# A two-layer graph network: counts kept for 70 groups instead of 75, and 15 addresses loaded at once

## The chip, the core and the metric

One core of one Trainium2 chip runs the whole program. The metric is device time in microseconds for one execution, the median over several runs; a profile of one execution stands beside it. The engines are TensorE (PE; PEld is its weight load), VectorE (DVE), ScalarE (ACT), GpSimd (POOL) and SyncE (SP). Each has a sequencer of its own (DVEq is VectorE's): it reads the engine's instructions in order, does register work, waits and branches itself, and hands the rest to the engine.

## The reference

3125 nodes have 32 features each; 53125 edges are sorted by target node.

```
h = relu(layernorm(x));  x = x + L0(h);  h = relu(layernorm(x));  x = x + L1(h)
L0: w = relu(edge_feat @ W1 + b1) @ W2 + b2          # 256 weights per edge
    message of an edge = products of h[src], edge_sh and w (8 scalars, 8 vectors)
    sum of the messages per target node, plus h times small fixed weights
L1: conv(a) = (sum of a[src] per target / degree) @ Wl + b + a @ Wr
    L1(h) = conv2(relu(conv1(h)))
```

So there are three sums over edges: of messages (phase 0), and of plain node rows in conv1 (phase 1) and conv2 (phase 2). In the last, the product with Wl is done first, so that 32 columns are summed.

## The kernel before

**Tiles.** The edges stand in 85 groups of 5 tiles of 125 edges. As they are sorted by target, the targets of one group lie in a short window of nodes; a group's sums go into `acc` (features x nodes) at the window's first node. That address depends on the data: it is loaded from memory into a register of VectorE's sequencer, checked against its limits, and used as the start of the addition. In phase 0 a group has one window of 48 nodes. In phases 1 and 2 a group has three (`QS`: tiles 0 and 1, tiles 2 and 3, tile 4; 20, 20 and 12 wide), so five groups, a unit, have 15 additions (`ADDS`).

**Phase 0**, `over_groups`: groups 0 to 7 are written out, a loop of four groups per pass follows, and the rest is written out again. GpSimd gathers `h[src]` (five indirect DMAs a group), ScalarE and TensorE make the weights, VectorE multiplies (lines 1062 to 1068), sums the products (1079) and adds the window of the group two back (1035). For the first `KEPT` = 75 groups it does more: `edge_hots` (1103, 1105) builds two comparisons per tile, TensorE multiplies them into counts (source block against window column, line 801), and ScalarE keeps these as bytes in `adjacency` (630).

**Phases 1 and 2** sum the node rows twice more. For kept groups there is no gather: the node features are split into three bf16 parts (`parts`, lines 1159 to 1162: a copy, a difference, a copy, a difference, 800 elements each), the bytes of a unit are widened to bf16 in five pieces (ScalarE four, line 681; VectorE the middle one, `widen`, line 1168), and 25 matmuls (858) multiply them into one of three PSUM banks. VectorE adds the 15 windows of the unit to `acc`. For the ten groups not kept, a batch, the rows are gathered from DRAM (50 indirect DMAs of GpSimd, line 515), VectorE compares (1220), TensorE sums (874) in two halves of five groups, and VectorE adds those 15 windows per half.

**The order**, `over_units`: units 0 to 2 are written out, units 3 to 11 are a loop of three units per pass, then come on VectorE the batch with both halves and units 12 to 14. TensorE too does the batch ahead of unit 12; ScalarE copies the next batch's indices after unit 12. VectorE widens unit u+1 at the start of unit u. `add_windows` (1171 to 1186) takes five groups in turn: one load of three addresses (1175), then three additions (1185), each waiting for the one before by a semaphore, as windows overlap. A `count` of the semaphore that isn't fixed at build time is computed in a register (1183).

**Around it.** After phase 1, TensorE turns `h` (`turn_h(1)`, seven banks by `TURN_BANKS[1]`, waits by `turn_needs`), `acc` is scaled by the inverse degrees, and conv1's products follow. After phase 2 the sums are turned back and added to `x`.

Of the kernel before, what the change touches and what calls it, by code (L numbers as in the profile page):

```python
# [30 lines left out]
GROUP = 5  # L31
# [14 lines left out]
NQ = len(QS)  # L46
# [7 lines left out]
UNIT = 5  # L54
UNITS = 15
KEPT = UNITS * UNIT
# [36 lines left out]
def gnn(nc, x_in, src_in, dst_tiles_in, dst_groups_in, ef_t_in, sh_in, w1_in, b1_in, w2_in, si0_in, si1_in,  # L93
        sage1_in, sage1_b_in, sage2_in, sage2_b_in, const_in, columns_in, out):
    ctx = ExitStack()
    with ctx:
# [198 lines left out]
        batch_src_ready = [sem(f"batch_src_ready{ph}") for ph in (1, 2)]  # L295
        batch_in = [[sem(f"batch_in{ph}{k}") for k in range(BATCH // 2)] for ph in (1, 2)]
        batch_hot_ready = [sem(f"batch_hot_ready{ph}") for ph in (1, 2)]
# [89 lines left out]
        def over_units(eng, unit, middle, before=BEFORE):  # L387


            for u in range(BANKS):  # L390
                unit(u, u, False)
            with eng.Fori(1, BEFORE // BANKS) as r:
                for c in range(BANKS):
                    unit(eng.snap(r * BANKS + c), c, True)
            for u in range(BEFORE, UNITS):
                if u == before:
                    middle()
                unit(u, u % BANKS, True)

        def of_block(t, b):  # L400
# [50 lines left out]
        def _(pool):  # L451
# [48 lines left out]
            for ph in (1, 2):  # L500
# [7 lines left out]
                def gather_batch(v, nb, ph=ph):  # L508

                    pool.wait_ge(batch_src_ready[ph - 1], nb)  # L510
                    pool.wait_ge(batch_free[ph - 1], nb)
                    pool.wait_ge(table_in[ph], 16)
                    pool.nop(nofuse=True)
                    for t in range(BATCH_TILES):
                        pool.indirect_dma_start(  # L515
                            out=batch_rows[:, t // GROUP, t % GROUP, :], out_offset=None, in_=tables[ph],
                            in_offset=bass.IndirectOffsetOnAxis(ap=batch_src[:, t:t + 1], axis=0),
                        ).then_inc(batch_in[ph - 1][t // (2 * GROUP)], 16)

# [3 lines left out]
        def _(act):  # L523
# [151 lines left out]
            for ph in (1, 2):  # L675
# [48 lines left out]
        def _(pe):  # L724
# [25 lines left out]

            turn_needs = {5: ADDS, 6: 2 * ADDS}
            turn_h(0)
# [12 lines left out]
            for ph in range(3):  # L765
# [81 lines left out]
                else:  # L847
                    def apply(u, c, again, ph=ph):

                        if again:  # L850
                            pe.wait_ge(sums_added[ph - 1], u * ADDS - (BANKS - 1) * ADDS)
                        for p in range(PIECES):
                            if p == 2:
                                pe.wait_ge(dve_pieces[ph - 1], u + 1)
                            else:
                                pe.wait_ge(act_pieces[ph - 1], u * (PIECES - 1) + (p + 1 if p < 2 else p))
# [7 lines left out]
                    def sum_batch(v, nb, ph=ph):  # L864

                        pe.wait_ge(batch_hot_ready[ph - 1], nb)
                        for g in range(BATCH):
                            if g % 2 == 0:
                                pe.wait_ge(batch_in[ph - 1][g // 2], nb * (2 * GROUP * 16))
                            if g % UNIT == 0:  # L870
                                pe.wait_ge(batch_added[ph - 1], nb * HALVES)
                            for tiles, off, w in QS:
# [4 lines left out]
                            if g % UNIT == UNIT - 1:  # L877
                                last.then_inc(batch_summed[ph - 1], 1)
                        pe.wait_ge(batch_summed[ph - 1], nb * HALVES + 1)
                        pe.nop(nofuse=True).then_inc(batch_free[ph - 1], 1)  # L880

                    pe.nop(nofuse=True).then_inc(batch_summed[ph - 1], 1)
# [22 lines left out]
        def _(dve):  # L905
# [221 lines left out]
            for ph in range(3):  # L1127
                if ph == 0:
# [13 lines left out]
                    for k in range(BLOCKS // TURNED):  # L1142
                        a, z = k * TURNED, (k + 1) * TURNED
                        dve.wait_ge(sums_turned[0], k + 1)
                        got = psum[:TILE, k, 0:TURNED * ROWS].rearrange("p (b r) -> p b r", r=ROWS)
                        scalars = x[:, a:z, 0:MUL]
                        vectors = x[:, a:z, MUL:FEAT].rearrange("p b (o m) -> p b m o", m=3)
                        for s_row, v_row in ((0, 3 * MUL), (2 * MUL, SUMS)):
                            vec.tensor_tensor(scalars, scalars, got[:, :, s_row:s_row + MUL], ALU.add)
                            done(vec.tensor_tensor(vectors, vectors, got[:, :, v_row:v_row + 3 * MUL]  # L1150
                                                   .rearrange("p b (m o) -> p b m o", m=3), ALU.add))
                        vec.tensor_scalar(degree[:, a:z], got[:, :, DEG], 1.0, None, ALU.max)
                    layernorm_relu(1, xc, sq)
                    vec.reciprocal(inv[:, :], degree[:, :]).then_inc(inv_ready, 1)
                else:
                    top, mid, lowest = (parts[:, :, k * FEAT:(k + 1) * FEAT] for k in range(PARTS))
                    vec.memset(parts[:, :, ROWS:128], 0.0)
                    dve.wait_ge(h_ready[1] if ph == 1 else y_ready, 1)
# [11 lines left out]

                    def add_windows(windows, rows, row, g0, sem_of, before, after=None, ph=ph):


                        for g in range(UNIT):
                            _, at = nc.values_load_multi_w_load_instructions(  # L1175
                                row[0:1, bass.ds((g0 + g) * NQ, NQ)], engines=(mybir.EngineType.DVE,), min_val=0,
                                max_val=NODES)
                            for q, (tiles, off, w) in enumerate(QS):
                                m = g * NQ + q
                                if after is not None and m == 0:  # L1180
                                    dve.wait_ge(*after)
                                elif before is not None or m:
                                    dve.wait_ge(sem_of[ph - 1], (0 if before is None else before) + m)
                                to = acc[0:rows, bass.ds(at[q], w)]
                                vec.tensor_tensor(to, to, windows[0:rows, g, off:off + w], ALU.add  # L1185
                                                  ).then_inc(sem_of[ph - 1], 1)

# [11 lines left out]

                    def unit(u, c, again, ph=ph, widen=widen, add_windows=add_windows):  # L1200

                        known = isinstance(u, int)
                        if not (known and u == UNITS - 1):
                            widen(u + 1, True)
                        dve.wait_ge(applied[ph - 1], u * PIECES + PIECES)
                        if known and u == BEFORE:
                            add_windows(applied_ps[c], ROWS, q_row0, u * UNIT, late_added, None,
                                        (batch_sums[ph - 1], batch_adds))
                        elif known and u > BEFORE:
                            add_windows(applied_ps[c], ROWS, q_row0, u * UNIT, late_added, (u - BEFORE) * ADDS)  # L1210
                        elif known and u == 0:
                            add_windows(applied_ps[c], ROWS, q_row0, 0, sums_added, None)
                        else:
                            add_windows(applied_ps[c], ROWS, q_row0, u * UNIT, sums_added, u * ADDS)

                    def batch(v, nb, ph=ph, add_windows=add_windows):

# [28 lines left out]

                    over_units(dve, unit, lambda batch=batch, move=move: over_batches(dve, n_pass, batch, move))
                    dve.wait_ge(late_added[ph - 1], (UNITS - BEFORE) * ADDS)
# [67 lines left out]
```

## Time and profile before

| | us |
|---|---|
| median of 3 runs | 1228.71 (1228.27 to 1229.39) |
| the profiled execution | 1229.46, its span 1227.2 |
| VectorE busy | 798.3 (65%) |
| TensorE, its weight load | 683.4 (56%), 423.9 |
| ScalarE, GpSimd busy | 553.9 (45%), 517.2 (42%) |

Times in the views are microseconds from the start of the span unless marked ns. "Busy" counts engine work alone: register work, waits and branches of a sequencer are not in it. "x3" in a timeline merges three instructions that follow each other, and the time beside it runs from the first's start to the last's end. "Idle ... <-issue" is idle time that ended with nothing that the profile shows as a releaser. The chain follows the work that ended last back in time.

### The profile page before, as it was taken

How to read it: one execution, taken by the hardware profiler on the slowest of the kernel's cores; microseconds unless marked ns; L12 is line 12 of the kernel's file. 1: busy time of each engine (PE TensorE's matmuls, PEld its weight loads, DVE VectorE, ACT ScalarE, POOL GpSimd, SP SyncE). 2: the span in 40 equal slices, each digit the busy share in tenths (PEclk: the TensorE clock that was granted, in tenths of full speed). 3: DMA queues.
4: the chain of work that ended last, by engine and by line, in shares of the span. 5: the costliest groups of instructions: out<-in, count | busy, mean ns of one | idle time of the engine just before them, and what ended most of it. 6: DMA issues, size and time to landing. Idle time of an engine off the chain costs nothing.

```text
span 1227.2 us, 19579 instructions
## 1 busy us (share of the span) xinstructions
PE 683.4 (56%) x3836; PEld 423.9 (35%) x3837; DVE 798.3 (65%) x2217; ACT 553.9 (45%) x1486; POOL 517.2 (42%) x565
## 2 busy tenths in 40 slices
PE   2676777777777777777768443432314733231322
PEld 1533444444444444444435432221312622121311
DVE  6299999999999999999998843223223433222133
ACT  3266666666666666666665253342113533332200
POOL 3376666666666666666776057200000375000000
PEclk9589888888888888888887666665566666665665
DMA  2111111111111111111111020000000000000000
GB/s 91 21 24 23 22 21 21 21 21 21 21 21 21 21 21 21 21 21 21 23 26 21 1 63 13 5 0 1 1 1 0 17 14 11 1 1 0 1 1 13
DMA packets 27953, 21.21 MB, mean 17 GB/s; under 512 B 12490, under 2 KB 26965, under 8 KB 27800
## 3 DMA queue, kind: packets, MB, share of 16 engines
q0 software_dynamic: 16800, 8.64, 4.6%
q1 hardware_dynamic: 9724, 10.17, 3.4%
q10 hardware_dynamic: 1372, 1.82, 0.5%
q14 instruction: 42, 0.34, 0.1%
q8 instruction: 15, 0.25, 0.1%
HBM read 18.96 MB, written 1.61 MB: 17 GB/s over the span
## 4 chain that ended last, share of the span: by engine, by line
DVE 42%; DVEq 26%; issue 24%; PE 6%; DMA 1%; SPq 0%; ACT 0%; ACTq 0%
DVEq L1175 18%; DVE prod L1068 7%; DVE acc L1185 7%; DVE column_hot L1105 6%; DVE row_hot L1103 4%; DVE prod L1065 3%; DVE msg L1079 3%; DVEq L1185 2%; DVE prod L1062 2%; DVEq L1030 2%; DVE dprod L1042 1%; DVE msg L1090 1%; DVE z_d L1048 1%; PE psum L858 1%; PE psum L895 1%
## 5 line engine op out<-in xcount | busy, mean ns | idle before, releaser
L490 POOL DMA_INDIRECT gath<-table,src_slot x425 | 411.5, 968 | 254.5 <-ACT src_slot L561 124.9
L1185 DVE TENSOR_TENSOR acc<-acc,psum 96x20 f32 (+3 forms) x510 | 85.9, 168 | 322.1 <-issue 264.9
L858 PE MATMUL psum<-piece,parts 125*128 125x260 bf16 x750 | 142.3, 374 | 251.8 <-DVE piece L1168 230.5
L681 ACT CAST piece<-adjacency 128x1300 bf16 (+1 forms) x120 | 144.3, 1271 | 227.5 <-PE psum L858 227.5
L630 ACT CAST adjacency<-psum 128x500 f32 (+3 forms) x225 | 116.9, 519 | 201.8 <-PE psum L801 199.4
L858 PEld LDWEIGHTS psum<-piece,parts 125*128 125x128 bf16 x750 | 96.3, 132 | 296.7 <-DVE piece L1168 237.9
L1079 DVE TENSOR_REDUCE msg<-prod 125x240 f32<-125x1920 f32 x85 | 182.1, 2143 | 1.0
L788 PE MATMUL psum<-w,hid 64*125 64x256 f32 x850 | 171.2, 429 | 0.0
L801 PE MATMUL psum<-column_hot,row_hot 125*128 125x500 bf16 (+1 forms) x375 | 137.4, 438 | 44.1 <-DVE column_hot L1105 42.9
L786 PE MATMUL psum<-bias_rows,bias_ones 64*125 64x256 bf16 x425 | 88.3, 344 | 112.9 <-DVE prod L1068 112.9
L1105 DVE TENSOR_SCALAR column_hot<-columns,key 125x500 bf16<-125x500 int16 (+1 forms) x375 | 128.3, 342 | 0.0
L515 POOL DMA_INDIRECT batch_rows<-table,batch_src x100 | 94.4, 944 | 61.5 <-DVEq L1192 31.6
L620 ACT ACTIVATE z_v<-gath,sh_all 125x24 f32<-125x24 f32 x425 | 112.9, 308 | 2.0 <-DVE prod L1068 2.0
L786 PEld LDWEIGHTS psum<-bias_rows,bias_ones 64*125 64x125 bf16 x425 | 39.8, 153 | 201.3 <-DVE prod L1068 144.4
L592 ACT ACTIVATE distance<-const,dst_rel 125x48 f32<-125x48 f32 x425 | 104.0, 322 | 0.0
L814 PEld LDWEIGHTS psum<-hot,msg 125*96 125x96 f32 x850 | 99.7, 193 | 8.5 <-DVE msg L1090 5.2
L814 PE MATMUL psum<-hot,msg 125*96 125x48 f32 x850 | 99.5, 272 | 4.9 <-DVE msg L1090 4.9
L1068 DVE TENSOR_TENSOR prod<-psum,z_v 125x960 f32<-125x960 f32 x85 | 97.3, 1145 | 0.0
L772 PE MATMUL psum<-ef,w 128*128 128x375 f32 x170 | 95.0, 650 | 1.4 <-ACT hid L587 1.4
L1103 DVE TENSOR_SCALAR row_hot<-columns,src_p 125x128 bf16<-125x128 int16 x375 | 95.3, 254 | 0.0
L788 PEld LDWEIGHTS psum<-w,hid 64*125 64x125 f32 x850 | 91.9, 226 | 9.5 <-issue 4.8
L506 POOL MEMSET acc<- 96x3173 f32 x2 | 5.5, 2740 | 182.4 <-PE psum L891 176.3
(139 smaller groups left out, 644.6 us busy)
## 6 DMA issues: line engine op xcount, KB each, us to landing
gath<-table,src_slot POOLq DMA_INDIRECT x425, 2.4
ef<-in_ef_t_dram SPq DMA_DIRECT2D x85, 46.9 KB
ef<-in_ef_t_dram SPq DMA_DIRECT2D x85, 31.2 KB
batch_rows<-table,batch_src POOLq DMA_INDIRECT x100, 2.4
table<-h ACTq DMA_DIRECT2D x3, 390.6 KB
inv_deg<-inv_row SPq DMA_DIRECT2D x1, 1171.9 KB, 7.4
sh_all<-in_sh_dram SPq DMA_DIRECT2D x1, 830.1 KB
x<-in_x_dram SPq DMA_DIRECT2D x1, 390.6 KB
```

Source lines behind the costliest of these rows:

```text
L490: pool.indirect_dma_start(out=gath[r][:, t, :], out_offset=None, in_=tables[0], in_offset=bass.IndirectOffsetOnAxis(ap=src_slot[r][:, t:t ...
L681: nc.scalar.copy(piece[p][:, :, :], adjacency[:, bass.ds(u * UNIT, UNIT), p * PIECE * CW: (p + 1) * PIECE * CW]).then_inc(act_pieces[ph - ...
L788: last = nc.tensor.matmul(weights_ps[s][:, t, :], hid[s][half:half + HID0, at * TILE:(at + 1) * TILE], w2[half:half + HID0, :], start=Fals ...
L801: last = nc.tensor.matmul(counts_ps[:, 0:BLOCKS * w], row_hot[s][:, t, :], column_hot[s][:, t, 0:BLOCKS * w], start=(t == tiles[0]), stop= ...
L814: last = nc.tensor.matmul(window_ps, msg[s][:, t, :], hot[r][:, t, :], start=(t == 0), stop=(t == GROUP - 1))
L858: last = nc.tensor.matmul(applied_ps[c], parts[:, p * PIECE + b, :], piece[p][0:TILE, :, b * CW:(b + 1) * CW], start=(p == 0 and b == 0), ...
L1068: vec.tensor_tensor(prod[:, :, 3:6, :, :].rearrange("p t m o i -> p t (m o i)"), w[:, :, 128:192].rearrange("p t (m n) -> p t m n", m=1).t ...
L1079: vec.tensor_reduce(msg[s][:, :, 0:SUMS].rearrange("p t (c o) -> p t c o", c=PATHS), prod[:, :, :, :, :], AX_X, ALU.add).then_inc(products ...
L1103: vec.tensor_scalar(row_hot[s][:, t, :], columns[:TILE, 0:128], src_p[:, bass.ds(i * GROUP + t, 1)], None, ALU.is_equal)
L1105: last = vec.tensor_scalar(column_hot[s][:, t, 0:BLOCKS * w], columns[:TILE, 0:BLOCKS * w], key_of[:, bass.ds(i * GROUP + t, 1)], None, AL ...
L1175: _, at = nc.values_load_multi_w_load_instructions(row[0:1, bass.ds((g0 + g) * NQ, NQ)], engines=(mybir.EngineType.DVE,), min_val=0, max_v ...
L1185: vec.tensor_tensor(to, to, windows[0:rows, g, off:off + w], ALU.add).then_inc(sem_of[ph - 1], 1)
```

## The change

`UNITS` goes from 15 to 14. What follows from it by the constants: `KEPT` is 70, `BATCH` 15 groups (75 gathers a phase), `HALVES` 3, and the loop of phase 0 makes one pass of four groups less, which are written out instead. The batch's PSUM banks are 3 to 5, so `TURN_BANKS[1]` is reordered and a turn waits for the first late addition (bank 2) and the last one (bank 1). The gathers signal one semaphore per half.

The 15 addresses of a unit or half are loaded by one call ahead of the wait for the unit's sums. The split into parts goes in five pieces, each with its own count, and TensorE's first unit waits for them one by one. TensorE does unit 12 ahead of the batch, VectorE widens unit 13 ahead of it, and ScalarE's copy of indices comes after all units. The fill of the parts' padding and the reciprocal of the degrees stand ahead of the layer norm.

```diff
-UNITS = 15
+UNITS = 14
-        TURN_BANKS = [[0, 1, 2, 3, 4, 5, 6], [5, 6, 7, 3, 4, 0, 1]]
+        TURN_BANKS = [[0, 1, 2, 3, 4, 5, 6], [6, 7, 2, 3, 4, 0, 1]]
...
-                over_units(act, unit, lambda copy_next=copy_next: over_batches(act, n_pass, copy_next), BEFORE + 1)
+                over_units(act, unit, lambda copy_next=copy_next: over_batches(act, n_pass, copy_next), BEFORE + 2)
...
-            turn_needs = {5: ADDS, 6: 2 * ADDS}
+            turn_needs = {2: 1, 5: ADDS, 6: 2 * ADDS}
...
+                            if not again and c == 0:
+                                pe.wait_ge(parts_ready[ph - 1], p + 1)
...
-                            if g % 2 == 0:
-                                pe.wait_ge(batch_in[ph - 1][g // 2], nb * (2 * GROUP * 16))
                             if g % UNIT == 0:
+                                pe.wait_ge(batch_in[ph - 1][g // UNIT], nb * (UNIT * GROUP * 16))
...
-                    pe.wait_ge(parts_ready[ph - 1], 1)
-                    over_units(pe, apply, lambda sum_batch=sum_batch: over_batches(pe, n_pass, sum_batch))
+                    over_units(pe, apply, lambda sum_batch=sum_batch: over_batches(pe, n_pass, sum_batch), BEFORE + 1)
...
-                        vec.tensor_scalar(degree[:, a:z], got[:, :, DEG], 1.0, None, ALU.max)
+                    vec.memset(parts[:, :, ROWS:128], 0.0)
+                    vec.reciprocal(inv[:, :], degree[:, :]).then_inc(inv_ready, 1)
                     layernorm_relu(1, xc, sq)
-                    vec.reciprocal(inv[:, :], degree[:, :]).then_inc(inv_ready, 1)
+                    dve.wait_ge(h_ready[1], 1)
                 else:
...
-                    done(vec.tensor_copy(top, h[:, :, :]))
-                    done(vec.tensor_tensor(xc[:, :, :], h[:, :, :], top, ALU.subtract))
-                    done(vec.tensor_copy(mid, xc[:, :, :]))
-                    vec.tensor_tensor(lowest, xc[:, :, :], mid, ALU.subtract).then_inc(parts_ready[ph - 1], 1)
+                    for p in range(PIECES):
+                        a, z = p * PIECE, (p + 1) * PIECE
+                        done(vec.tensor_copy(top[:, a:z, :], h[:, a:z, :]))
+                        done(vec.tensor_tensor(xc[:, a:z, :], h[:, a:z, :], top[:, a:z, :], ALU.subtract))
+                        done(vec.tensor_copy(mid[:, a:z, :], xc[:, a:z, :]))
+                        vec.tensor_tensor(lowest[:, a:z, :], xc[:, a:z, :], mid[:, a:z, :], ALU.subtract
+                                          ).then_inc(parts_ready[ph - 1], 1)
...
-                        for g in range(UNIT):
-                            _, at = nc.values_load_multi_w_load_instructions(
-                                row[0:1, bass.ds((g0 + g) * NQ, NQ)], engines=(mybir.EngineType.DVE,), min_val=0,
-                                max_val=NODES)
+                    def places(row, g0):
+
+                        _, at = nc.values_load_multi_w_load_instructions(
+                            row[0:1, bass.ds(g0 * NQ, ADDS)], engines=(mybir.EngineType.DVE,), min_val=0,
+                            max_val=NODES)
+                        return at
...
+                        for m in range(ADDS):
+                            g, (tiles, off, w) = m // NQ, QS[m % NQ]
+                            if before is not None:
+                                dve.wait_ge(sem_of[ph - 1], before + m)
+                            elif m:
+                                dve.wait_ge(sem_of[ph - 1], m)
+                            to = acc[0:rows, bass.ds(at[m], w)]
+                            vec.tensor_tensor(to, to, windows[0:rows, g, off:off + w], ALU.add
+                                              ).then_inc(sem_of[ph - 1], 1)
...
-                        if not (known and u == UNITS - 1):
+                        if not (known and u in (BEFORE, UNITS - 1)):
                             widen(u + 1, True)
+                        at = places(q_row0, u * UNIT)
                         dve.wait_ge(applied[ph - 1], u * PIECES + PIECES)
...
+                            at = places(q_row, v * BATCH + k * UNIT)
                             dve.wait_ge(batch_summed[ph - 1], nb * HALVES + k)
-                            add_windows(batch_ps[k], FEAT, q_row, v * BATCH + k * UNIT, batch_sums, before)
+                            add_windows(batch_ps[k], FEAT, at, batch_sums, before)
...
+                    def middle(batch=batch, move=move, widen=widen):
+
+                        widen(BEFORE + 1, True)
+                        over_batches(dve, n_pass, batch, move)
```

## Rows read from the trace of the kernel before

**Rows 1.** the page's chain that ended last: shares of the span by engine

```profile
DVE 42%; DVEq 26%; issue 24%; PE 6%; DMA 1%; SPq 0%; ACT 0%; ACTq 0%
```

**Rows 2.** lines 1175, 1030: engine, operation, count, ns min/median/max, first and last start

```profile
L1175 DVEq TENSOR_LOAD <-q_row x170: 739/745/766, 716.1 to 1210.7; - x170
...
L1030 DVEq TENSOR_LOAD <-base_row x85: 300/306/318, 71.4 to 688.6; - x85
```

**Rows 3.** chain from 727.5 to 742.5, unit 1: start us, us, what

```profile
733.07 0.16 DVE acc L1185
...
733.87 0.19 DVEq L1175
...
734.15 0.19 DVEq L1175
...
734.82 0.18 DVE acc L1185
```

**Rows 4.** timeline 868 to 946: start, us, engine, line, op, operands, count, [idle before]

```profile
871.17 0.78 DVE L1185 TENSOR_TENSOR acc<-acc,psum 96x20 f32 x3 [1.77 <-issue]
874.86 1.19 DVE L1220 TENSOR_TENSOR batch_hot<-const,rel 125x800 f32<-125x800 f32 x2 [2.91 <-issue]
...
876.27 5.50 PE L874 MATMUL psum<-batch_hot,batch_rows 125*32 125x20 f32 x100 [25.56 <-DVE batch_hot L1220]
881.10 0.74 DVE L1185 TENSOR_TENSOR acc<-acc,psum 32x20 f32 x3 [5.06 <-issue]
...
894.07 0.75 DVE L1185 TENSOR_TENSOR acc<-acc,psum 32x20 f32 x3 [2.06 <-issue]
...
904.57 0.75 DVE L1185 TENSOR_TENSOR acc<-acc,psum 32x20 f32 x3 [1.78 <-issue]
...
908.83 0.78 DVE L1185 TENSOR_TENSOR acc<-acc,psum 96x20 f32 x3 [0.37 <-issue]
...
942.64 0.78 DVE L1185 TENSOR_TENSOR acc<-acc,psum 96x20 f32 x3 [1.59 <-issue]
```

**Rows 5.** the chain of waits from 755 to 770, unit 3, in the loop

```profile
757.91 0.11 DVE acc L1185
...
759.86 0.18 DVE acc L1185
```

**Rows 6.** the chain over the whole span: products of groups 55, 67, 75, 84

```profile
479.68 1.06 DVE prod L1068
...
571.67 1.06 DVE prod L1068
...
631.58 1.08 DVE prod L1068
...
685.21 1.08 DVE prod L1068
```

**Rows 7.** timeline of VectorE around the loop over units, phase 1, then phase 2

```profile
751.47 0.78 DVE L1185 TENSOR_TENSOR acc<-acc,psum 96x20 f32 x3 [1.59 <-issue]
...
1011.11 0.78 DVE L1185 TENSOR_TENSOR acc<-acc,psum 96x20 f32 x3 [1.59 <-issue]
...
1055.32 1.51 DVE L1168 CAST piece<-adjacency 128x1300 bf16 x1 [3.01 <-issue]
...
1141.55 0.78 DVE L1185 TENSOR_TENSOR acc<-acc,psum 96x20 f32 x3 [2.13 <-issue]
```

**Rows 8.** timeline: the split of 800 elements, and an operation of 160

```profile
706.39 0.93 DVE L1159 CAST parts<-h 125x800 bf16<-125x800 f32 x1
...
1221.08 0.33 DVE L1277 TENSOR_TENSOR h<-x,h 125x160 f32<-125x160 f32 x1
```

**Rows 9.** groups of instructions from 690 to 1227: busy us, mean ns, idle before

```profile
L515 POOL DMA_INDIRECT batch_rows<-table,batch_src x100 | 94.4, 944 | 61.5 <-DVEq L1192 31.6 <-issue 29.9
```

**Rows 10.** DMA queues from 752 to 792, then 1050 to 1062: packets, MB, share

```profile
q14 instruction: 2, 0.02, 0.1%
...
q14 instruction: 4, 0.03, 1.0%
```

More of the change, by code:

```diff
@@ L295, in gnn @@
         batch_src_ready = [sem(f"batch_src_ready{ph}") for ph in (1, 2)]
-        batch_in = [[sem(f"batch_in{ph}{k}") for k in range(BATCH // 2)] for ph in (1, 2)]
+        batch_in = [[sem(f"batch_in{ph}{k}") for k in range(HALVES)] for ph in (1, 2)]
         batch_hot_ready = [sem(f"batch_hot_ready{ph}") for ph in (1, 2)]
@@ L398, in over_units @@
                 unit(u, u % BANKS, True)
+            if before == UNITS:
+                middle()
         def of_block(t, b):
@@ L517, in gather_batch @@
                             in_offset=bass.IndirectOffsetOnAxis(ap=batch_src[:, t:t + 1], axis=0),
-                        ).then_inc(batch_in[ph - 1][t // (2 * GROUP)], 16)
+                        ).then_inc(batch_in[ph - 1][t // (UNIT * GROUP)], 16)
                 over_batches(pool, n_pass, gather_batch)
@@ L1145, in _ @@
                         got = psum[:TILE, k, 0:TURNED * ROWS].rearrange("p (b r) -> p b r", r=ROWS)
+                        vec.tensor_scalar(degree[:, a:z], got[:, :, DEG], 1.0, None, ALU.max)
                         scalars = x[:, a:z, 0:MUL]
@@ L1151, in _ @@
                                                    .rearrange("p b (m o) -> p b m o", m=3), ALU.add))
-                        vec.tensor_scalar(degree[:, a:z], got[:, :, DEG], 1.0, None, ALU.max)
+                    vec.memset(parts[:, :, ROWS:128], 0.0)
+                    vec.reciprocal(inv[:, :], degree[:, :]).then_inc(inv_ready, 1)
                     layernorm_relu(1, xc, sq)
-                    vec.reciprocal(inv[:, :], degree[:, :]).then_inc(inv_ready, 1)
+                    dve.wait_ge(h_ready[1], 1)
                 else:
                     top, mid, lowest = (parts[:, :, k * FEAT:(k + 1) * FEAT] for k in range(PARTS))
-                    vec.memset(parts[:, :, ROWS:128], 0.0)
-                    dve.wait_ge(h_ready[1] if ph == 1 else y_ready, 1)
-                    done(vec.tensor_copy(top, h[:, :, :]))
-                    done(vec.tensor_tensor(xc[:, :, :], h[:, :, :], top, ALU.subtract))
-                    done(vec.tensor_copy(mid, xc[:, :, :]))
-                    vec.tensor_tensor(lowest, xc[:, :, :], mid, ALU.subtract).then_inc(parts_ready[ph - 1], 1)
+                    if ph == 2:
+                        dve.wait_ge(y_ready, 1)
+                    for p in range(PIECES):
[5 more added lines that the diff above has]
+                                          ).then_inc(parts_ready[ph - 1], 1)
                     def widen(u, again, ph=ph):
@@ L1169, in widen, with add_windows @@
                                                                       3 * PIECE * CW]).then_inc(dve_pieces[ph - 1], 1)
-                    def add_windows(windows, rows, row, g0, sem_of, before, after=None, ph=ph):
-                        for g in range(UNIT):
-                            _, at = nc.values_load_multi_w_load_instructions(
-                                row[0:1, bass.ds((g0 + g) * NQ, NQ)], engines=(mybir.EngineType.DVE,), min_val=0,
-                                max_val=NODES)
[L1178 to L1186, printed above, removed]
+                    def places(row, g0):
[3 more added lines that the diff above has]
+                        return at
+                    def add_windows(windows, rows, at, sem_of, before, ph=ph):
+                        for m in range(ADDS):
[7 more added lines that the diff above has]
+                                              ).then_inc(sem_of[ph - 1], 1)
                     dve.wait_ge(counts_kept, n_pass * (KEPT * NQ))
@@ L1198, in _, with unit, batch @@
                     batch_adds = dve.snap(n_pass * (BATCHES * HALVES * ADDS))
-                    def unit(u, c, again, ph=ph, widen=widen, add_windows=add_windows):
+                    def unit(u, c, again, ph=ph, widen=widen, add_windows=add_windows, places=places):
                         known = isinstance(u, int)
-                        if not (known and u == UNITS - 1):
+                        if not (known and u in (BEFORE, UNITS - 1)):
                             widen(u + 1, True)
+                        at = places(q_row0, u * UNIT)
                         dve.wait_ge(applied[ph - 1], u * PIECES + PIECES)
                         if known and u == BEFORE:
-                            add_windows(applied_ps[c], ROWS, q_row0, u * UNIT, late_added, None,
-                                        (batch_sums[ph - 1], batch_adds))
+                            dve.wait_ge(batch_sums[ph - 1], batch_adds)
+                            add_windows(applied_ps[c], ROWS, at, late_added, None)
                         elif known and u > BEFORE:
-                            add_windows(applied_ps[c], ROWS, q_row0, u * UNIT, late_added, (u - BEFORE) * ADDS)
+                            add_windows(applied_ps[c], ROWS, at, late_added, (u - BEFORE) * ADDS)
                         elif known and u == 0:
-                            add_windows(applied_ps[c], ROWS, q_row0, 0, sums_added, None)
+                            add_windows(applied_ps[c], ROWS, at, sums_added, None)
                         else:
-                            add_windows(applied_ps[c], ROWS, q_row0, u * UNIT, sums_added, u * ADDS)
-                    def batch(v, nb, ph=ph, add_windows=add_windows):
+                            add_windows(applied_ps[c], ROWS, at, sums_added, u * ADDS)
+                    def batch(v, nb, ph=ph, add_windows=add_windows, places=places):
                         dve.wait_ge(batch_free[ph - 1], nb)
@@ L1245, in move @@
                         dve.wait_ge(moved[ph - 1], j * 5 + 5)
-                    over_units(dve, unit, lambda batch=batch, move=move: over_batches(dve, n_pass, batch, move))
+                    def middle(batch=batch, move=move, widen=widen):
+                        widen(BEFORE + 1, True)
+                        over_batches(dve, n_pass, batch, move)
+                    over_units(dve, unit, middle)
                     dve.wait_ge(late_added[ph - 1], (UNITS - BEFORE) * ADDS)
```

4 lines of the change are left out of this document (2 added, 2 removed).

## The prediction, made before the changed kernel was run

> **What bounds the kernel now.** Read the chain of waits first. VectorE and its sequencer (DVE, DVEq) with "issue" make up 92% of it [rows 1]: the kernel runs as fast as VectorE's stream. Over half of that is not arithmetic (DVEq 26%, issue 24%, DVE itself 42%). The sequencer fetches an address into a register, checks it, and only then hands out the small addition that uses it. So the next view is the line of those fetches: 170 loads of three addresses at 745 ns, beside 85 loads of one address at 306 ns on another line [rows 2]. Then the chain inside one unit: from the last addition of one group to the first of the next is 733.07 to 734.82, 1.75 us, in which VectorE adds nothing [rows 3]. Inside a group the additions follow each other at 0.305 us (three take 0.78 [rows 4], one 0.17 to 0.18). In the loop over units the same gap is 757.91 to 759.86, 1.95 us, as the row's address and the semaphore counts are computed at run time [rows 5]. The front loop over edge groups is bound by VectorE too, and is cheaper in the last ten groups, whose counts are not kept [rows 6].
>
> **Loading 15 addresses at once.** From one address to three the load grows by (745 - 306) / 2 = 0.22 us per address [rows 2]; the check behind it costs 0.28 per address (733.87 to 734.15 [rows 3]). Both are paid 15 times per unit whether in one go or in five; only what is fixed in a gap can go, 1.75 - 3 x 0.50 = 0.25 us, or 1.95 - 1.50 = 0.45 in the loop. On the other side, where a gap stood, two additions now follow at 0.305. So:
> - unit outside the loop: before 5 x 1.75 + 10 x 0.305 = 11.80; after (0.25 + 15 x 0.50) + 14 x 0.305 = 7.75 + 4.27 = 12.02, a loss of 0.2.
> - unit in the loop: before 5 x 1.95 + 3.05 = 12.80; after 7.95 + 4.27 = 12.22, a gain of 0.58.
>
> A load of 15 is in no row. Its bounds are 0.745 (as long as one of three) and 15 x 0.306 = 4.59 (each address a load by itself); I take the line through the two rows, 0.306 + 14 x 0.22 = 3.38, as both lie on the same engine and differ in nothing else. Over 34 such loads (14 + 3 a phase, two phases) the ends lie 34 x 2.64 = 90 us below and 34 x 1.21 = 41 above. The Trainium skill, Runtime: NRT & Kernel Launch, section "Instruction fetch mechanics", gives about 200 ns per register "even for bulk", for loads from HBM: against the name of the change it says that loading in bulk spares little, and by it, as an estimate, the load takes 3.0 us and the sum below falls by 13. The rows, from on-chip memory, say 220 and are used.
>
> Nine units per phase are in the loop: -9 x 0.58 = -5.2. Units 1 and 2 lie outside: +0.4. The widening copy (1.5 us [rows 7]) stands ahead of the load, and runs on the engine while the sequencer loads; that cover grows from 1.7 to 7.7 us. TensorE and ScalarE, which wait for VectorE's piece, wait as before.
>
> **The stretch after the loop.** Before, from the last addition of unit 11 (871.17 + 0.61 = 871.78) to the last of unit 14 (942.64 + 0.61 = 943.25): 71.5 us for two batch halves and three units [rows 4]. After, it is three halves and two units. The first comparison starts at 874.86 as now; unit 13's copy runs under the three short loads ahead of it, in the 2.91 us idle there. The addresses follow some 0.4 later and no longer wait for the sums: first addition at 875.3 + 7.9 = 883.2 (now 881.10). The sums of half 0 are ready: comparisons 1.19 x 1.5 to 876.7, and 5.50 / 2 on TensorE to 879.5, 3.7 us ahead. A half is 14 x 0.295 = 4.1. The gap between halves, 2.06 + 0.16 = 2.22 in the row of 894.07, grows by 12 x 0.50 to 8.2; the one to unit 12, 905.16 to 908.83, from 3.7 to 9.7. So 883.2 + 4.1 + 2 x (8.2 + 4.1) + 9.7 + 4.3 + (7.75 + 4.27) = 937.9, 5.3 earlier. In the stretch now about 1.0 us is small stalls (each of half 1 and the units 12 and 14 is 0.3 to 0.4 longer than its gaps and additions make it); I leave them as they are: -4.3 a phase.
>
> The unit 12 that TensorE now computes ahead of the batch needs banks free since unit 9. One more transpose waits for the very last addition; its copy lies beside VectorE's first scaling, and I take 0.1 for both ends of that.
>
> **Start of each phase.** The four 800-element operations (0.93 to 0.99 each) become twenty of 160, some 0.33 each by the row of that size [rows 8], with 0.03 between: 6.6 instead of 3.9 us. TensorE may start 2.5 us earlier, yet needs VectorE's copy, which comes 2.7 later. But the first unit's 7.75 us of addresses no longer stand behind its product; before, 1.75 did. Both shift its additions by about the same: 0, between -3 and +3. The fill and the reciprocal that move ahead of the layer norm stay on the same engine's path.
>
> **The front loop.** A looped kept group takes (571.67 - 479.68) / 12 = 7.67, one written out (631.58 - 571.67) / 8 = 7.49, one not kept (685.21 - 631.58) / 9 = 5.96 [rows 6]. Five groups change from kept to not kept: -5 x 1.53 = -7.6; four more are written out: -4 x 0.18 = -0.7. Sum -8.3. The 25 gathers that this adds per phase, (944 + 300) ns each on GpSimd [rows 9], make 75 x 1.25 = 94 us; begun at some 713, after the split from 706.39 [rows 8], they land before 810, 60 us ahead of the batch. This cover is not near its end.
>
> **The loop's way back.** From the last addition of unit 2 to that of unit 11 phase 1 takes 752.08 to 871.78 = 119.7, phase 2 1011.72 to 1142.16 = 130.4, with the same instructions [rows 4, 7]. The 10.7 us stand behind the branch: at 1055.32 the engine had idled 3.01 for nothing but issue, and four instruction packets of 8 KB landed in those 12 us [rows 10]. By the code a pass issues about 270 VectorE instructions: 15 groups, each with the operation for its row, a load, two instructions per address to check it, and three per addition (its count, its address, itself), 17 in all, and some 14 around them. After, 12 loads and 12 row addresses fewer: about 245. The first pass of phase 1 brought two packets [rows 10], so one holds some 130, and 270 reach over three packets or four, by where the pass begins; 245 never reach over four. I take it that three stay and four don't, and that phase 2 gets phase 1's time: -10.7.
>
> **Sum.** Front -8.3; phase 1: -5.2 + 0.4 - 4.3 + 0.1 = -9.0; phase 2 -9.1 without the branch, and -10.7 with it gone: -37.1. The profiled execution took 1229.46 (its span 1227.2 and 2.3 around it), 0.75 above the median 1228.71. 1229.46 - 37.1 = 1192; against the median 1191.6. I say 1192.
>
> **Rivals.**
> 1. Each address is a trip by itself (slower). Load 4.59, +41: 1233, more with gaps between the trips. It decides from 3.38 + 37.1 / 34 = 4.47 us a load. For it: nothing shows that one instruction takes 15. Against: three cost 2.4 times one, not 3. Chance 0.08, a quarter of it near no change.
> 2. The load costs as much for 15 as for 3: 1192 - 90 = 1102; VectorE would still be last, at 9.4 a unit. Against: the two rows' slope. Chance 0.04.
> 3. The way back still misses. In phase 2 alone: 1192 + 10.7 = 1203; in both phases 1213. For it: both loops now lie elsewhere, and the 245 is a count from the code's form. The Trainium skill, same page and section, has two blocks of 16 KiB, fetched in sequence, and a branch out of them waits for a fetch; a pass over a block's border would then pay in both phases, the 1213. The trace differs: packets of 8 KB, and phase 1 pays nothing. Chance 0.14, a third of it for both.
> 4. The gain leaks off VectorE's path: gathers of 5 x 1.25 = 6.2 per group bind the not-kept groups (15 x 0.3 = 4 us), and both phase starts lose 2.7: 1192 + 10 = 1202. Against: ten such groups run at 5.96 now. Chance 0.10.
>
> Forecast: 0.64, its own range 1184 to 1200. The range 1177 to 1213 takes in rivals 3 and 4 and a load longer or shorter by 0.4 us (a slope off by 0.03 per address); it leaves out 1 and 2 and some of the tails. A measurement tells 0.2%, 2.5 us, from no change: faster 0.92, same 0.02, slower 0.06.
>
> **What would show it.** 34 loads near 3.4 us on the line of the fetches, and after each fifteen additions 0.305 apart; near 4.6 or 0.75, the sum falls. Loop units at 12.7 instead of 13.3 in both phases, no 3 us of issue behind the branch, and no instruction packets in the later passes of either phase. Last additions of the phases 4 us nearer to unit 11's. Groups 70 to 74 at 5.96. A wait of TensorE's batch on gathers, or of the first unit's additions on the split, would be the steps I set at nothing.

## The result and the profile after

The changed kernel took 1170.04 us (median of four runs, 1169.63 to 1170.44), the kernel before 1228.71: a ratio of 0.9522 [0.9503 to 0.9541]. A fourth run of the kernel before took 1301.11 us, in the chip's slower state, and is not compared. The prediction was 1192, with a range of 1177 to 1213. The direction was right, the gain was 59 us where 37 were forecast, and the time lies 7 us under the range.

The chain that ended last, shares of the span by engine, on the page of the changed kernel (it answers [rows 1]):

```profile
DVE 45%; issue 25%; DVEq 22%; PE 6%; DMA 1%; SPq 0%; ACT 0%; ACTq 0%
```

VectorE's stream is still the bound. Of it the sequencer's share (DVEq) fell most, from 26% to 22% of a shorter span. The line that fetches addresses says how (operation, count, ns min/median/max, first and last start; it answers [rows 2]):

```profile
L1180 DVEq FUSED_REGOPS  x534: 64/183/198, 708.8 to 1149.8; - x178
...
L1180 DVEq TENSOR_LOAD <-q_row x34: 1533/3389/3405, 707.2 to 1142.1; - x34
```

The median of 3389 ns is the predicted 3.38 us almost to the digit. The minimum, less than half of it, is no term of the prediction. In the order of issue, ns:

```
phase 1, units 0-11:  1571 3394 3396 3394 1559 3389 3398 3391 1550 3383 3382 3389
         batch halves 0-2:  3395 1556 3390      units 12, 13:  1548 3403
phase 2, units 0-11:  1534 3401 3401 3399 1555 3387 3405 3382 1533 3395 3386 3382
         batch halves 0-2:  3394 1551 3389      units 12, 13:  1556 3403
```

Ten loads are short (1.53 to 1.57), 24 are long, and they stand at the same places in both phases: units 0, 4, 8 and 12, and the second batch half. A unit's addresses begin 15 words of 4 bytes behind the last unit's, at byte 60u; that is a multiple of 16 for u = 0, 4, 8, 12, and of the three halves it holds for the second alone (byte 960 of its row). A multiple of 8 is not enough (unit 2, byte 120, is long), and one of 32 isn't needed (unit 4, byte 240, is short). In VectorE's timeline (start us, us, engine, line, operation, operands, count, [idle before]) the difference is what stands ahead of each fifteen additions, here units 2 to 5 of phase 1:

```profile
737.83 4.38 DVE L1195 TENSOR_TENSOR acc<-acc,psum 96x20 f32 x15 [6.58 <-issue]
742.38 1.51 DVE L1175 CAST piece<-adjacency 128x1300 bf16 x1 [0.17 <-issue]
750.40 4.09 DVE L1195 TENSOR_TENSOR acc<-acc,psum 96x20 f32 x14 [6.51 <-issue]
...
761.23 4.38 DVE L1195 TENSOR_TENSOR acc<-acc,psum 96x20 f32 x15 [4.62 <-PE psum L862]
...
773.64 0.48 DVE L1195 TENSOR_TENSOR acc<-acc,psum 96x20 f32 x2 [6.45 <-PE psum L862]
```

From the first addition of one unit to that of the next: 12.57 us to unit 3, 10.83 to unit 4 (the short load), 12.41 to unit 5. The idle time ahead of unit 4 is 4.62 instead of some 6.5. The releaser named there is a product of TensorE; yet the sequencer's last check of an address in this unit starts at 760.9, 0.3 ahead of the additions at 761.23, and so the sequencer came last here too (fetch line from 755 to 762, operation, count, ns, first and last start):

```profile
L1180 DVEq SEQ_ASSERT  x15: 23/23/23, 757.0 to 760.9; - x15
L1180 DVEq TENSOR_LOAD <-q_row x1: 1559/1559/1559, 755.2 to 755.2; - x1
```

The front loop is read from its products, in the chain over the whole span (groups 67, 70, 75 and 84; it answers [rows 6]):

```profile
571.13 1.06 DVE prod L1070
...
593.64 1.08 DVE prod L1070
...
623.62 1.08 DVE prod L1070
...
676.98 1.08 DVE prod L1070
```

(593.64 - 571.13) / 3 = 7.50 for a kept group that is written out; (676.98 - 593.64) / 14 = 5.95 for one not kept, groups 70 to 74 among them. The front loop's last product now comes 8.2 us earlier. The loop over units ends at these rows, unit 11 of phase 1 and phase 2 (timeline of VectorE; it answers [rows 4, 7]):

```profile
848.33 3.77 DVE L1195 TENSOR_TENSOR acc<-acc,psum 96x12 f32 x13 [0.23 <-DVE acc L1195]
...
1089.59 2.27 DVE L1195 TENSOR_TENSOR acc<-acc,psum 96x20 f32 x8 [0.25 <-DVE acc L1195]
```

The ends, 852.10 and 1091.86 less the unit 2 ends in front of them (742.21 and 981.71), make 109.9 and 110.15: both phases alike now, where 119.7 and 130.4 stood. From 1018 to 1092, the later passes of phase 2, one instruction packet landed; from 780 to 852, those of phase 1, none.

### The profile page after: what moved, and what is told of

Its sections match the earlier page's. It is cut to its first block, busy times and chain, and to the rows that moved or that the text cites. A ratio compares the mean times of both kernels' runs of the same rounds, so it can differ in the third digit from the quotient of the medians.

```text
span 1168.7 us, 19276 instructions
## 1 busy us (share of the span) xinstructions
PE 681.9 (58%) x3861; PEld 424.2 (36%) x3862; DVE 788.6 (67%) x2196; ACT 536.0 (46%) x1463; POOL 565.2 (48%) x612
## 4 chain that ended last, share of the span: by engine, by line
DVE 45%; issue 25%; DVEq 22%; PE 6%; DMA 1%; SPq 0%; ACT 0%; ACTq 0%
DVEq L1180 15%; DVE prod L1070 8%; DVE acc L1195 8%; DVE column_hot L1107 6%; DVE row_hot L1105 4%; DVE prod L1067 3%; DVE msg L1081 3%; DVEq L1195 2%; DVE prod L1064 2%; PE psum L862 2%; DVEq L1032 2%; DVE dprod L1044 1%; DVE z_d L1050 1%; DVE msg L1092 1%; PE psum L897 1%
## 5 line engine op out<-in xcount | busy, mean ns | idle before, releaser
L683 ACT CAST piece<-adjacency 128x1300 bf16 (+1 forms) x112 | 134.5, 1271 | 169.8 <-PE psum L862 169.8
L632 ACT CAST adjacency<-psum 128x500 f32 (+3 forms) x210 | 109.0, 519 | 189.7 <-PE psum L803 188.9
L517 POOL DMA_INDIRECT batch_rows<-table,batch_src x150 | 141.6, 944 | 81.0 <-issue 45.1
L862 PEld LDWEIGHTS psum<-piece,parts 125*128 125x128 bf16 x700 | 93.4, 137 | 222.0 <-DVE piece L1175 159.7
L790 PE MATMUL psum<-w,hid 64*125 64x256 f32 x850 | 168.3, 420 | 0.0
L803 PE MATMUL psum<-column_hot,row_hot 125*128 125x500 bf16 (+1 forms) x350 | 128.3, 438 | 38.2 <-DVE column_hot L1107 37.8
L1107 DVE TENSOR_SCALAR column_hot<-columns,key 125x500 bf16<-125x500 int16 (+1 forms) x350 | 120.4, 344 | 0.0
L816 PEld LDWEIGHTS psum<-hot,msg 125*96 125x96 f32 x850 | 99.9, 194 | 10.7 <-issue 5.6
L790 PEld LDWEIGHTS psum<-w,hid 64*125 64x125 f32 x850 | 89.5, 217 | 9.0 <-issue 3.5
L1105 DVE TENSOR_SCALAR row_hot<-columns,src_p 125x128 bf16<-125x128 int16 x350 | 91.2, 260 | 0.0
L589 ACT ACTIVATE hid<-psum,b 128x375 f32<-128x375 f32 x85 | 48.2, 567 | 59.2 <-PE psum L774 34.3
```

What stands on the lines that cost most here:

```text
L517: pool.indirect_dma_start(out=batch_rows[:, t // GROUP, t % GROUP, :], out_offset=None, in_=tables[ph], in_offset=bass.IndirectOffsetOnAxi ...
L683: nc.scalar.copy(piece[p][:, :, :], adjacency[:, bass.ds(u * UNIT, UNIT), p * PIECE * CW: (p + 1) * PIECE * CW]).then_inc(act_pieces[ph - ...
L790: last = nc.tensor.matmul(weights_ps[s][:, t, :], hid[s][half:half + HID0, at * TILE:(at + 1) * TILE], w2[half:half + HID0, :], start=Fals ...
L816: last = nc.tensor.matmul(window_ps, msg[s][:, t, :], hot[r][:, t, :], start=(t == 0), stop=(t == GROUP - 1))
L862: last = nc.tensor.matmul(applied_ps[c], parts[:, p * PIECE + b, :], piece[p][0:TILE, :, b * CW:(b + 1) * CW], start=(p == 0 and b == 0), ...
L1105: vec.tensor_scalar(row_hot[s][:, t, :], columns[:TILE, 0:128], src_p[:, bass.ds(i * GROUP + t, 1)], None, ALU.is_equal)
```

## Experiments

**Is it where a load begins?** If the start of the 15 words decides, padding each unit's addresses to 16 words makes all 34 loads short; if it is the order (the first load, every fourth), it does nothing. A second kernel moves the unit's table by one word, which should move the short loads to units 1, 5, 9 and 13.

```diff
+STRIDE = 16
...
-                            row[0:1, bass.ds(g0 * NQ, ADDS)], engines=(mybir.EngineType.DVE,), min_val=0,
+                            row[0:1, bass.ds(g0 * STRIDE, ADDS)], engines=(mybir.EngineType.DVE,), min_val=0,
...
-                        at = places(q_row0, u * UNIT)
+                        at = places(q_row0, u)
```

This is the first kernel's edit, cut short: the two tables are also written 16 words a unit.

> The changed kernel with the addresses of each unit of five groups laid out 16 words apart instead of 15, so that each of the 34 loads begins at a multiple of 64 bytes. Theory (a load of 15 is short where it begins at a multiple of 16 bytes, units 0, 4, 8, 12 and one half of the batch in the changed kernel): all 34 loads take 1.53 to 1.57 us, none 3.39; 24 x 1.84 = 44 us less, about 1126. Rival 1 (every fourth load is short by the order in which they are issued, or by where the instruction lies): again 10 short and 24 long, 1170. Rival 2 (a load is short when something else is idle): no fixed pattern, between the two.

> The changed kernel with the addresses of the units moved by one word (4 bytes) in memory, nothing else. Theory (16 bytes): units 1, 5, 9 and 13 have the short load, units 0, 4, 8 and 12 the long one, in both phases; the halves keep theirs; the time stays at 1170. Rival (order of issue or place of the instruction): units 0, 4, 8 and 12 stay short.

The padded kernel took 1125.7 us, ratio 0.9166 [0.9151 to 0.9181], 44 less than the change. Its fetch line:

```profile
L1182 DVEq TENSOR_LOAD <-q_row x34: 1534/1546/1575, 706.3 to 1098.0; - x34
```

All 34 are short, and 24 x 1.84 = 44.2 is what the time fell by. The moved table took 1169.74 (a single run), as the change did, with as many short loads in other places:

```
phase 1, units 0-11:  3397 1567 3389 3395 3395 1549 3397 3383 3384 1550 3382 3383
         batch halves 0-2:  3394 1556 3391      units 12, 13:  3396 1565
```

Units 1, 5, 9 and 13 are short, in phase 2 too; the halves, whose table wasn't moved, are as before. The start of the load decides, and a multiple of 16 bytes is what makes it short. The order, as a cause, falls.

**What is the one load worth, and what the rest?** Two kernels take the change apart: the changed kernel with each unit's 15 addresses fetched by five loads of three, all ahead of its additions; and the kernel before (75 kept, its old order) with one load of 15.

```diff
-                        _, at = nc.values_load_multi_w_load_instructions(
-                            row[0:1, bass.ds(g0 * NQ, ADDS)], engines=(mybir.EngineType.DVE,), min_val=0,
-                            max_val=NODES)
+                        at = []
+                        for g in range(UNIT):
+                            at += nc.values_load_multi_w_load_instructions(
+                                row[0:1, bass.ds((g0 + g) * NQ, NQ)], engines=(mybir.EngineType.DVE,), min_val=0,
+                                max_val=NODES)[1]
```

> The changed kernel with one part undone: the 15 addresses of a unit are loaded by five loads of three, all ahead of the unit's additions. Theory (the 18 us that the prediction missed are the ten short loads; the rest is fixed parts of the gaps): each set takes 5 x 0.745 and its gaps, 3.9; ten sets lose 2.3 to 2.7 and 24 lose 0.5 to 0.9: some +43, and the loop's pass is near 270 instructions again, so that it pays 10 more per phase where it begins badly: 1213 or 1224. Rival (the gain lies in the order around the batch and in the counts, the loads are hidden): under 1185.

> The kernel before with one part of the change alone: the 15 addresses of a unit or half in one load, behind the wait as before; 75 groups kept, 15 units, batch of ten. Theory: 10 of 34 loads are short again (units 0, 4, 8, 12 and half 0), -18; loop units -0.6 each, -11; the pass is 24 instructions shorter and phase 2 loses its 10.7: about 1189. By the prediction's terms without short loads 1207. Rival (the load in one go is worth nothing without the new order): 1225 to 1229.

The first took 1216.64, ratio 0.9908 [0.9892 to 0.9925], 46.6 over the change; the second 1186.16, ratio 0.9655 [0.9639 to 0.9671]. Their fetch lines, in that order:

```profile
L1182 DVEq TENSOR_LOAD <-q_row x170: 737/746/767, 706.2 to 1193.0; - x170
```

```profile
L1174 DVEq TENSOR_LOAD <-q_row x34: 1542/3386/3406, 715.4 to 1158.1; - x34
```

A unit's five loads cost 5 x 0.746 = 3.73, and what lies between them, against 3.39 or 1.55; of the two times expected, 1213 and 1224, the first is met within 4 us. The second came within 3 us of the 1189 expected. So of the 59 us some 42 come with the one load alone (1186.16 against the 1228.55 beside it), which counts phase 2's branch too, and 16 with the rest: 70 kept groups and the new order.

The first kernel shows one thing more. Its pass of the loop over units issues 269 VectorE instructions, as in the kernel before (the change has 245), and yet its units 3 to 11 take 122.2 us in phase 1 and 122.4 in phase 2: neither phase pays the 10.7 us.

**Does the way back depend on where the loop lies?** The prediction held that phase 2's 10.7 us go because a pass becomes shorter. A rival is the place alone. To tell them apart, the kernel before got extra instructions on VectorE ahead of phase 1's loop, which move both loops and leave a pass as long as it was. A first pair put empty instructions there.

```diff
+for _ in range(16 if ph == 1 else 0):      # 32 in the second
+    dve.nop(nofuse=True)
```

> The kernel before with 16 empty instructions on VectorE's sequencer ahead of phase 1's loop over units, nothing else: all that follows lies 16 instructions later in its stream. Theory (the 10.7 us of phase 2 are instructions fetched again behind the branch, which depends on where the pass of 269 begins): the phases change places, phase 1 takes 130 from unit 2 to unit 11 and phase 2 120; the whole within 1 us of 1229. Rival (something in phase 2 itself, such as its data or transfers): phase 1 stays at 120 and phase 2 at 130.

> The same with 32 empty instructions. Theory: neither phase's pass now reaches over four packets; both take 120, and the kernel before gets 10.7 us faster less the 32 instructions (1 to 2 us): 1219 to 1220. Rival (phase 2 itself): 1230.

1228.47 and 1228.43 (ratio 1.0001 [0.9991 to 1.0011]): nothing, and nothing learnt, as empty instructions without a wait or an increment did not reach the program: both traces hold 19580 instructions, the kernel before 19579. A second pair gave each of them an increment of an unused semaphore (19595 and 19611 instructions).

```diff
+    dve.nop(nofuse=True).then_inc(shifted, 1)
```

> The kernel before with 16 semaphore increments on VectorE's sequencer ahead of phase 1's loop over units: the empty instructions of the two runs before were not issued, these are. Theory (place of the pass): phase 1 takes 130 from unit 2 to unit 11 and phase 2 120; the whole 1229 to 1231. Rival (something in phase 2 itself): phase 1 120, phase 2 130.

> The same with 32 increments. Theory: both phases take 120; the kernel before gets 10.7 faster, less up to 3 us for the increments where VectorE sets the end: 1218 to 1221. Rival: 1229 to 1232.

1218.31 (a single run) with 16 and 1220.00 with 32 (ratio 0.9934 [0.9917 to 0.995]). With 16, units 3 to 11 take 120.3 and 119.95 us; with 32, 119.96 and 119.65: phase 2's 10.7 us go by place alone, with a pass of the same length. The branch in phase 2 of the kernel with 16, which answers the row of 1055.32 [rows 7]:

```profile
1050.33 0.78 DVE L1186 TENSOR_TENSOR acc<-acc,psum 96x20 f32 x3 [1.77 <-issue]
1051.59 1.51 DVE L1169 CAST piece<-adjacency 128x1300 bf16 x1 [0.49 <-issue]
```

The copy behind the branch waits 0.49 where 3.01 stood. But the half of the expectation on phase 1 missed. Its first pass brought three packets where that of the kernel before had brought two [rows 10], and by "three stay and four don't" it should have turned slow; it did not. The packets there (DMA queues from 750 to 792):

```profile
q14 instruction: 3, 0.02, 0.2%
```

None followed until 871. So three packets before the branch can stay, and the count of packets alone does not decide. In phase 2 of the kernel before, the third packet began at 1052.12 and took 0.51, while the branch was taken at 1052.25; in phase 1 of this kernel the last began at 791.06, 0.55 before the branch at 791.61, and took 0.34. That the branch found a fetch under way is a reading that fits both; no run varied it alone, and it stays open.

**What is left on the sequencer?** Besides the load each address has a check against its limits. The next three kernels leave these checks out; the arithmetic stays. One has the changed kernel with padded tables, one the kernel before's order and 75 kept, padded, with one load; the third is the first with loads of 16 words, the last of them unused. The edit that takes a check out:

```diff
-max_val=NODES)
+max_val=NODES, skip_runtime_bounds_check_because="...")
```

> The kernel with padded addresses (16 words apart) without the check of each address against its limits: two instructions of 0.275 us per address fewer, 510 times. If VectorE's sequencer still sets the end: 1126 - 140 = 986. Against it: a unit then takes 6.4 us, twelve of them some 80, and the 75 gathers of a phase take 94: the batch would wait some 20 us for them in each phase, 1026; or TensorE's 25 matmuls or ScalarE's four copies (5 us each with the waits) become last, later still.

> The kernel before (75 groups kept, 50 gathers a phase, its order) with the padded addresses, one load of 15 and no check. From the run with the one load alone, 1186: 24 long loads become short, -44, and 510 checks go, -140: 1002. The gathers take 62 us and end ahead of the batch. If gathers are what holds the kernel with 70 groups and no check, this one is faster than that by 15 to 30 us though its front loop is 8 us longer; if TensorE or ScalarE holds both, it is slower.

> The run without checks (padded addresses), with loads of 16 words instead of 15, the last one unused. Theory (a load that begins at a multiple of 16 bytes fetches four words at a time, what is left over one by one: 0.087 + 3 x 0.27 + 3 x 0.22 = 1.55): 16 words are four fours, 0.087 + 4 x 0.27 = 1.16; 34 x 0.39 = 13 us off VectorE's stream, of 988.5; some of it is lost where the batch waits for gathers, 975 to 985. Rival (0.1 us per word in an aligned load): 1.65, and 992.

The first took 988.53 (986 was expected), ratio 0.8047 [0.8034 to 0.8061]; the second 997.03 (1002), 0.8119 [0.8105 to 0.8132]; the third 986.71, 0.8037 [0.8023 to 0.805], no clear difference from the first. From 1125.7 to 988.5 is 137 us for 510 checks, 0.27 each; the prediction had 0.28 from [rows 3]. The first and second differ by 8.5, about what the front loop gives to 70 kept counts. Had the gathers held the first, the second, with 25 fewer a phase, should by its expectation have been 15 to 30 us faster; it was slower.

The third missed its expectation, and the reason shows. The fetch line of the first, then of the third:

```profile
L1182 DVEq TENSOR_LOAD <-q_row x34: 1533/1544/1557, 706.1 to 966.0; - x34
```

```profile
L1184 DVEq TENSOR_LOAD <-q_row x34: 1096/1102/1116, 706.6 to 963.8; - x34
```

Sixteen words take 0.44 less than fifteen, and units 3 to 11 take 3.95 us less in each phase, nine times 0.44 (the last addition of unit 11 of phase 1 starts at 779.65, was 783.72). Yet the batch of phase 1 ends only 0.3 earlier. TensorE's last batch half of phase 1, in the timelines of the first and of the third:

```profile
801.73 2.84 PE L878 MATMUL psum<-batch_hot,batch_rows 125*32 125x20 f32 x50 [7.50 <-DMA batch_rows<-table,batch_src]
```

```profile
801.38 2.84 PE L880 MATMUL psum<-batch_hot,batch_rows 125*32 125x20 f32 x50 [11.19 <-DMA batch_rows<-table,batch_src]
```

It starts at the same time in both, when GpSimd's gathers have landed; the earlier VectorE only lengthens the wait, from 7.50 to 11.19. In the first kernel's chain that ended last GpSimd now has a share:

```profile
DVE 44%; issue 25%; POOL 14%; PE 7%; DVEq 6%; DMA 1%; SPq 0%; ACT 0%; POOLq 0%; ACTq 0%
```

The sequencer is down to 6%, from 22% in the changed kernel and 17% in the padded one; the gathers, in neither chain before, are 14%. In the first kernel they are level with VectorE's stream, as the second shows; in the third they are the bound, and there 70 kept counts (75 gathers a phase instead of 50) begin to cost.

**The price of a load by size and start.** The third kernel, with 40 loads added at the end of VectorE's stream in phase 2 (1, 2, 3, 4, 5, 6, 8, 12, 15 and 16 words, begun at words 0 to 3 of the table); one small addition uses each. Its whole time, 1055.4 us in a single run, holds the added loads and is not compared.

> The kernel without checks and with loads of 16 words, with 40 more loads at the end of VectorE's stream in phase 2, whose values serve one small addition each on memory no longer in use: 1 to 16 words, begun at word 0, 1, 2 and 3. It measures the load by itself. Theory: begun at 1, 2 or 3 words the load takes 0.087 + 0.22 per word (16: 3.6); begun at 0 it takes 0.087 + 0.27 per whole four + 0.22 for each left over (4: 0.36; 8: 0.63; 15: 1.55; 16: 1.16; 1 to 3 as the others). Rival: begun at 0, 0.1 per word whatever the number (4: 0.47, 8: 0.87, 16: 1.65).

The chain of waits of this kernel (start us, us, what), the loads begun at word 0, then some of those begun at word 1:

```profile
970.56 0.31 DVEq L1275
971.19 0.54 DVEq L1275
972.04 0.75 DVEq L1275
973.10 0.35 DVEq L1275
973.76 0.62 DVEq L1275
974.70 0.84 DVEq L1275
975.85 0.60 DVEq L1275
976.76 0.85 DVEq L1275
977.93 1.55 DVEq L1275
979.79 1.10 DVEq L1275
981.20 0.30 DVEq L1275
981.82 0.53 DVEq L1275
982.66 0.74 DVEq L1275
983.71 0.96 DVEq L1275
...
993.38 3.38 DVEq L1275
997.07 3.60 DVEq L1275
```

Begun at word 0 (a multiple of 16 bytes), four words take 0.35, eight 0.60, twelve 0.85, sixteen 1.10: 0.25 per whole four. What is left over costs about as much as elsewhere, 0.2 to 0.27 a word (fifteen: 1.55, more than sixteen). Begun at word 1, 2 or 3 each word costs 0.22, whatever the size. Up to three words the start makes no difference: 0.75 and 0.74.

## Why the prediction was wrong

By its own terms; the differences are those of the profiled runs, 58.5 in all (1229.46, span 1227.2, to a span of 1168.7).

- **The load of 15, the step that failed.** This term of the sum was set at 3.38 for all 34, on the line through [rows 2], with "a slope off by 0.03 per address" as its spread. For 24 loads that is right to 0.01. Ten begin at a multiple of 16 bytes and take 1.55: 10 x 1.84 = 18.4 us that the sum lacks. The mechanism (address fetches on VectorE's path, a price per word) was right; the term was mis-sized. The line joined sizes 1 and 3, both too short for the cheaper kind of load to show, for in [rows 2] a load of three takes 739 to 766 wherever it begins. The prediction carried bounds of 0.745 to 4.59 for this load, and gave the lower end, as the flat load of rival 2, 0.04. A mix of both was among neither the terms nor the rivals. -37.1 - 18.4 = -55.5, and the remaining 3.0 are spread over the steps below.
  The Trainium skill, Runtime: NRT & Kernel Launch, section "Instruction fetch mechanics", has about 200 ns per register "even for bulk"; the trace agrees for loads off a 16-byte start (220), and differs for those on one: 1.55 / 15 = 0.10 us a word, and 1.10 / 16 = 0.07 in the last experiments. There the measurement counts.
- **Front loop, -8.3:** -8.2. Groups 70 to 74 ran at (623.62 - 593.64) / 5 = 6.00, where 5.96 was said.
- **Start of the phases, 0:** to the last addition of unit 0, -2.1 and -1.8; a short load is in each (1.84), so the rest of the start, with the split as twenty operations, nets next to nothing.
- **Units 1 and 2, +0.4 a phase:** +0.24 and +0.26.
- **Nine units in the loop, -5.2:** -9.8 in phase 1, of which two short loads make 3.7; the other 6.1 are 0.9 more than said, 0.1 a unit.
- **The stretch after the loop, -4.3:** -8.8 and -8.1, of which two short loads make 3.7 each; the rest, 5.1 and 4.4, is at most 0.8 more. That the stalls left in the sum (1.0 us) are partly gone would account for it; no run shows them one by one.
- **The way back, -10.7:** -20.3 in phase 2's nine units; less the 9.8 of phase 1, -10.5. The outcome held, its reason did not. "Three stay and four don't" is refuted by phase 1 of the kernel with 16 increments, whose first pass brought three packets, one more than before, and which paid nothing. Phase 2 of that kernel loses the 10.7 us with a pass as long as before, and the kernel with five loads of three has the long pass too and pays nowhere. So the place alone can do it, the shorter pass is not shown to be the cause, and that the term came out was in part luck: rival 3, with 0.14, was a fair risk that did not come.
- **The gathers, at nothing:** held here. They are near their end only when the checks are gone too.
- **Rivals 1 and 4** (each address a trip; a leak off VectorE's path) show nowhere.

## What to carry over

Where a sequencer loads addresses from a table, lay the table out so that each load begins at a multiple of 16 bytes and fetches whole fours: sixteen words in 1.10 us against 3.60 here, worth 44 us of 1170 with the padding alone. Then count what the sequencer does per address behind the load: here the limit checks, 137 us, were three times the padding. And a price per word read from loads of one and three held for a load of fifteen only off a 16-byte start: where the bounds of an unmeasured term lie 90 us below and 41 above in the sum, the range has to reach well towards them.

## What the runs showed of the hardware

- VectorE's address load: 0.31 + 0.22 us per further word off a 16-byte start; on one, 0.35, 0.60, 0.85 and 1.10 for 4, 8, 12 and 16 words.
- Sixteen extra instructions ahead of a loop took 9.6 us off the time (a single run; 7.9 with 32): a branch back waits for a fetch or not (3.01 or 0.49 us before the next copy) by where it lies. What about the place decides stays open.
- A check of one address against its limits costs 0.27 us of VectorE's path, more than its share of a padded load (0.10).
